# Swin window attention on one core: two window pairs at a time on TensorE, scores one chunk ahead

### What is the reference?

```python
def _swin_block(x, p, shift, rpi, amask):
    ...
    xw = _window_partition(h)
    qkv = (xw @ p['qkv_w'].T + p['qkv_b']).reshape(B_, N, 3, NH, HD).transpose(2, 0, 3, 1, 4)
    q, k, v = (qkv[0], qkv[1], qkv[2])
    attn = jnp.einsum('bhnd,bhmd->bhnm', q * SCALE, k)
    attn = attn + p['rpb'][rpi].transpose(2, 0, 1)[None]
    if shift > 0:
        ...
        attn = attn.reshape(B_ // nW, nW, NH, N, N) + amask[None, :, None]
        ...
    attn = jax.nn.softmax(attn, axis=-1)
    o = jnp.einsum('bhnm,bhmd->bhnd', attn, v).transpose(0, 2, 1, 3).reshape(B_, N, C)
    ...
```

### What does the change do?

`P` gets eight places, so that two chunks are held at once (`4 * k + g`, k the parity of the chunk). The scores run a whole chunk ahead: the iteration of chunk n computes all four S of chunk n+1. TensorE takes pairs two at a time: T T S S W W, twice, with QK of chunk n+2 first and V last. ScalarE evacuates the keys first, the queries later, and takes the exponential of pair 2 of chunk n+1 last and that of pair 3 in the next chunk's iteration. VectorE keeps its step (now a function), moved by two pairs. The prologue grows by two maxima, shifts, sums and divisions, one S and one exponential. `QK` gets a wait for the queries' evacuation, S too.

```diff
-                P = psb("P", [128, 4, NH, SLOT])
+                P = psb("P", [128, 8, NH, SLOT])
...
                             def head_keys(n, b, w, k):
                                 e.wait_ge(on["windows_staged"].sem, on["windows_staged"].at(n + 1))
-                                e.wait_ge(on["keys_evacuated"].sem, on["keys_evacuated"].at(n))
+                                e.wait_ge(on["queries_evacuated"].sem, on["queries_evacuated"].at(n))
...
                             def scores(n, g, k):
+                                e.wait_ge(on["queries_evacuated"].sem, on["queries_evacuated"].at(n + 1))
...
                                 n, b, w, k = now
-                                transposes(n, 0)
-                                scores(n, 3, k)
-                                weighted(n, 0, k)
-                                transposes(n, 1)
-                                scores(n + 1, 0, 1 - k)
                                 head_keys(*then)
-                                weighted(n, 1, k)
-                                transposes(n, 2)
-                                scores(n + 1, 1, 1 - k)
-                                weighted(n, 2, k)
-                                transposes(n, 3)
-                                scores(n + 1, 2, 1 - k)
+                                for g in (0, 2):
+                                    transposes(n, g, k)
+                                    transposes(n, g + 1, k)
+                                    scores(n + 1, g, 1 - k)
+                                    scores(n + 1, g + 1, 1 - k)
+                                    weighted(n, g, k)
+                                    weighted(n, g + 1, k)
                                 head_values(*then)
-                                weighted(n, 3, k)
                             loop_chunks(e, head, main)
...
                                 n, b, w, k = now
+                                keys(*then)
                                 evacuate(n, 0)
-                                exponentials(n, 2)
+                                exponentials(n, 3, k)
+                                evacuate(n, 1)
+                                queries(*then)
+                                exponentials(n + 1, 0, 1 - k)
                                 values(n + 1, 1 - k)
-                                exponentials(n, 3)
-                                evacuate(n, 1)
-                                head_keys(*then)
                                 evacuate(n, 2)
-                                exponentials(n + 1, 0)
-                                exponentials(n + 1, 1)
                                 evacuate(n, 3)
+                                exponentials(n + 1, 1, 1 - k)
...
                                 e.copy(tokens(b, w), slots(O[:].rearrange("c (s t) -> c s t", s=NW))).then_inc(on["outputs_evacuated"].sem, 1)
+                                exponentials(n + 1, 2, 1 - k)
                             loop_chunks(e, head, main)
...
                                 n, b, w, k = now
-
-                                for early, late in (((n, 2), (n, 1)), ((n, 3), (n, 2)),
-                                                    ((n + 1, 0), (n, 3)), ((n + 1, 1), (n + 1, 0))):
-                                    take_maxima(*early)
-                                    sum_up(*late)
-                                    shift_scores(*early)
-                                    divide(*late)
+                                for g in range(4):
+                                    step((n + 1, g, 1 - k), (n + 1, g - 1, 1 - k) if g else (n, 3, k))
                             loop_chunks(e, lambda *chunk: None, main)
```

More of the change, by code:

```diff
@@ L589, in scores, with transposes @@
                                 last.then_inc(on["scores_ready"].sem, 1)
-                            def transposes(n, g):
+                            def transposes(n, g, k):
                                 e.wait_ge(on["probs_normalised"].sem, on["probs_normalised"].at(4 * n + g + 1))
@@ L638, in _, with keys, queries @@
                             e.nop(nofuse=True).then_inc(on["probs_evacuated"].sem, 2)
-                            def head_keys(n, b, w, k):
+                            def keys(n, b, w, k):
+                                e.wait_ge(on["qk_ready"].sem, on["qk_ready"].at(n + 1))
+                                e.wait_ge(on["keys_by_head"].sem, on["keys_by_head"].at(n))
+                                e.activation(ksb[:].rearrange("c s t -> c (s t)"), QK[C:128, :], ACT.Identity,
+                                                  bias=col(f"kb{l}")).then_inc(on["keys_evacuated"].sem, 1)
+                            def queries(n, b, w, k):
                                 e.wait_ge(on["qk_ready"].sem, on["qk_ready"].at(n + 1))
@@ L657, in head, with exponentials @@
                             def head(n, b, w, k):
-                                head_keys(n, b, w, k)
+                                keys(n, b, w, k)
+                                queries(n, b, w, k)
                                 if n == 0:
                                     values(n, k)
-                            def exponentials(n, g):
+                            def exponentials(n, g, k):
                                 e.wait_ge(on["shifted"].sem, on["shifted"].at(4 * n + g + 3))
-                                e.activation(P[:, g, :, 0:WN], P[:, g, :, 0:WN], ACT.Exp).then_inc(on["exponentials_ready"].sem, 1)
+                                e.activation(P[:, 4 * k + g, :, 0:WN], P[:, 4 * k + g, :, 0:WN], ACT.Exp).then_inc(on["exponentials_ready"].sem, 1)
                             def evacuate(n, g):
-                                e.wait_ge(on["probs_transposed"].sem, on["probs_transposed"].at(4 * n + g + 5))
+                                e.wait_ge(on["probs_transposed"].sem, on["probs_transposed"].at(4 * n + g + 9))
                                 e.copy(pT[:, g % 2], T[g % 2][:, :]).then_inc(on["probs_evacuated"].sem, 1)
@@ L713, in divide, with step @@
                                 e.wait_ge(on["sums_inverted"].sem, on["sums_inverted"].at(4 * n + g + 1))
-                                e.tensor_tensor(P[:, g, :, 0:WN], P[:, g, :, 0:WN],
+                                e.tensor_tensor(P[:, 4 * k + g, :, 0:WN], P[:, 4 * k + g, :, 0:WN],
                                                 inverse[:, g % 2].unsqueeze(2).broadcast_to([128, NH, WN]), ALU.mult).then_inc(on["probs_normalised"].sem, 1)
+                            def step(early, late):
+                                take_maxima(*early[0:2])
+                                if late:
+                                    sum_up(*late)
+                                shift_scores(*early)
+                                if late:
+                                    divide(*late)
                             def main(now, then=None):
                                 if not now:
-                                    for g in range(2):
-                                        take_maxima(0, g)
-                                        shift_scores(0, g)
-                                    sum_up(0, 0)
-                                    divide(0, 0)
+                                    for g in range(4):
+                                        step((0, g, 0), (0, g - 1, 0) if g else None)
                                     return
                                 n, b, w, k = now
-                                for early, late in (((n, 2), (n, 1)), ((n, 3), (n, 2)),
-                                                    ((n + 1, 0), (n, 3)), ((n + 1, 1), (n + 1, 0))):
-                                    take_maxima(*early)
-                                    sum_up(*late)
-                                    shift_scores(*early)
-                                    divide(*late)
+                                for g in range(4):
+                                    step((n + 1, g, 1 - k), (n + 1, g - 1, 1 - k) if g else (n, 3, k))
                             loop_chunks(e, lambda *chunk: None, main)
```

31 lines of the change are left out of this document (13 added, 18 removed).

### What does the profiler show before the change?

One profiled execution on the slowest core, in us unless ns is written; L12 is line 12 of the kernel. 1 busy time (PEld: TensorE's weight loads), 2 busy tenths in 40 slices (PEclk: granted clock), 3 DMA queues, 4 the chain that ended last, 5 costly groups with the idle time before them and its releaser, 6 DMA issues. The chain is left out here.

```text
span 2555.7 us, 44194 instructions
## 1 busy us (share of the span) xinstructions
PE 2191.3 (86%) x16456; PEld 1027.9 (40%) x16456; DVE 1706.4 (67%) x3403; ACT 1229.2 (48%) x2208; POOL 852.0 (33%) x451
## 2 busy tenths in 40 slices
PE   3249999896599996785999899999999998799997
PEld 0135555443355553343333333344333333444443
DVE  5669999776599996667655545654555553487874
ACT  1146766565466664465233333333333333456564
POOL 4746666523466665323200000000000000266665
PEclk9999999897599998895999999999999999799999
DMA  0000000000000000002000000000000000000000
GB/s 25 4 0 1 0 0 0 3 1 4 1 1 0 0 0 1 4 16 60 12 1 1 1 1 1 1 1 1 1 1 1 1 1 1 1 8 12 8 12 15
DMA packets 8772, 12.82 MB, mean 5 GB/s; under 512 B 4087, under 2 KB 6188, under 8 KB 8396
## 3 DMA queue, kind: packets, MB, share of 16 engines
q1 hardware_dynamic: 8652, 11.20, 1.7%
HBM read 4.77 MB, written 3.21 MB: 3 GB/s over the span
## 5 line engine op out<-in xcount | busy, mean ns | idle before, releaser
L1299 ACT ACTIVATE pexp<-bank 128x448 f32<-128x448 f32 x672 | 330.3, 542 | 605.4 <-PE bank L1221 489.1
L551 POOL TENSOR_TENSOR kbd<-ksb,heads 64x3136 f32<-64x3136 f32 x70 | 387.4, 5534 | 256.3 <-ACT ksb L645 256.3
L1337 DVE TENSOR_REDUCE tmx<-bank 128x1 f32<-128x896 f32 x300 | 324.3, 1090 | 193.2 <-PE bank L1202 191.1
L1479 POOL TENSOR_TENSOR astat<-astat,neghalf 112x8 f32<-112x8 f32 x14 | 23.3, 1663 | 1007.0 <-DVE astat L1549 1007.0
L1244 PE MATMUL bank<-pexp,vst 128*64 128x448 f32 x1344 | 271.5, 546 | 0.1
L251 POOL TENSOR_TENSOR stat<-stat,neghalf 112x8 f32<-112x8 f32 x98 | 163.4, 1668 | 266.0 <-DVE stat L225 261.9
L587 PE MATMUL bank<-kbd,qwin 113*64 113x392 f32 x1060 | 240.0, 533 | 0.2
L697 DVE TENSOR_REDUCE mx<-bank 128x8 f32<-128x392 f32 x262 | 147.5, 563 | 89.2 <-PE bank L587 88.8
L664 ACT ACTIVATE P<-P 128x392 f32<-128x392 f32 x262 | 141.6, 541 | 128.7 <-DVE P L703 128.5
L1221 PE MATMUL bank<-qp,kno 64*128 64x448 f32 x672 | 172.5, 590 | 20.2 <-ACT pexp L1299 20.0
L1221 PE MATMUL bank<-qp,kno_late 64*128 64x448 f32 x672 | 170.7, 589 | 20.0 <-ACT pexp L1299 19.9
(11 more groups left out here) (181 smaller groups left out, 3570.3 us busy)
## 6 DMA issues: line engine op xcount, KB each, us to landing
out<-xr SPq DMA_DIRECT2D x28, 112.0 KB
kno<-kno SPq DMA_DIRECT2D x2, 784.0 KB, 7.2
kno_late<-kno_late SPq DMA_DIRECT2D x2, 784.0 KB, 8.3
px<-in_x SPq DMA_DIRECT2D x4, 196.0 KB
ew<-in_ew SPq DMA_DIRECT2D x3, 256.0 KB, 3.9
biasT<-in_ext SPq DMA_DIRECT2D x1, 704.0 KB
biasQ<-in_extq SPq DMA_DIRECT2D x1, 704.0 KB
qwin<-in_ident SPq DMA_DIRECT2D x32, 9.4 KB
```

Of the source, the lines that this page charges most:

```text
L551: e.tensor_tensor(kbd[0:C, k], ksb[:, :, 0:WN].unsqueeze(2).broadcast_to([C, NW, NH, WN]), heads[:].unsqueeze(1).unsqueeze(3).broadcast_to ...
L1299: e.activation(pexp[:, t % 8], score_bank(b, q, t)[:, 0:HALF], ACT.Exp).then_inc(on["attn_exponentials"].sem, 1)
L1337: e.tensor_reduce(out=tmx[:, s, c // 2:c // 2 + 1], in_=M[:, :, 0:HALF], axis=mybir.AxisListType.XY, op=ALU.max).then_inc(on["side_taken"] ...
```

### How fast was the old version?

| what | value |
|---|---|
| median of 3 runs | 2560.37 us (2554.53 to 2563.73) |
| the profiled execution, its own time | 2557.48 us |
| its span in the profile | 2555.7 us |
| TensorE busy (matmul) | 2191.3 us, 86% of the span |
| VectorE busy | 1706.4 us, 67% |
| ScalarE busy | 1229.2 us, 48% |
| GpSimd busy | 852.0 us, 33% |

### Faster or slower?

The kernel now needs 0.84% less time.

The changed kernel takes 2539.68 us (median of 4 runs, 2535.14 to 2541.15) against 2560.69 for the kernel before beside it (4 runs, 2554.53 to 2563.73). The ratio is 0.9916, 95% interval 0.9899 to 0.9934: 21 us faster. The forecast was faster too, with 2549 close to the middle of its range, so the direction holds, the time lies inside the range, and the gain was about twice the forecast one. The two profiles, on which the rest is worked out, differ by 17.7 us of span; the profiled execution of the change, 2541.15, is the slowest of its four.

What follows compares the result with a forecast made beforehand. A ring through VectorE, ScalarE and TensorE bounds the kernel. Loops -13.4, clears +3.6, loop ends +5.4 and prologues -3.6 sum to -8.0 us from 2557.48, giving 2549.5, set at 2549; range 2533 to 2567.

Steps and rivals of the forecast that it cites:

- The ring: TensorE and VectorE loop from S(n+1,0) over a shift, S(n+1,3), W, V, QK, T to S: 9.19 us a chunk against 9.43.
- The two steps without a row: On TensorE, W to W (0.21 to 0.36, taken 0.22) and T to T (0.44 to 0.58, taken 0.44).
- The rule on tiling modes: On TensorE, changing the tiling mode drains the engine, tiles of one mode do not: T T and W W cost no drain.
- The branch: Loop branch on TensorE, moved from between W and T to between V and QK: still 0.30 us, a quarter per chunk, 9.27.
- The prologues: Before each of three loops, the first output copy comes 0 to 1.5 us earlier, taken as 1.2: 3.6 us back.
- Clears: At both block starts, clearing the doubled P takes 1.8 us more on GpSimd, covered by nothing: 3.6 us lost.
- loop ends: At the ends of three loops VectorE finishes last, 3.4 us after the output copy instead of 1.6: 5.4 us lost.
- Rival 1: Three TensorE pauses (W to V, V to QK, QK to T) vanish: ring 8.75 to 9.05, 2523 to 2541 us; chance 0.17.
- Rival 2: On TensorE, T T and W W each pay the pause anyway: ring 9.48, 18 us worse than forecast, 2567; chance 0.13.
- Rival 3: Clock rises one chunk later in each of three loops, TensorE idling in the prologue: 16.6 us lost, 2566; chance 0.10.
- Rival 4: GpSimd takes over, keys and staging for `kbd` coming late: chunk stays about 9.43, 2563 us; chance 0.10.
- the prediction's list: Profile signs if right: copies 9.2 apart, VectorE idle 0.5, shift releasing S(n+1,3), ScalarE waiting for QK, clear 3.6, loop ending on division.

Runs made afterwards that it cites:

- QK in the gap: QK moved into TensorE's wait between T(n,2) and T(n,3), keys and queries behind the third evacuation, against the changed kernel: 2663.07 us, ratio 1.0409.
- the two pairs that differ only in the clear: Only P's unused columns cleared, against the change (2534.5 to 2539.68 us) and against V between T(n,2) and T(n,3) (2501.8 to 2501.97 us).

### Why was the prediction right, and where its sum was off?

**The ring: right, term by term.** S to maximum 0.93 (0.93 forecast), the step 2.14 (2.14), to the end of the shift 1.50 (1.50), to S(n+1,3) 0.05 (0.06), S to W 0.81 (0.81), W W to V 0.59 (0.22 + 0.36), V to QK 1.08 (1.04), QK to T 1.05 (1.11), T T to S 1.02 (0.44 + 0.58): 9.17 against 9.19. The two steps without a row came out at the low ends taken for them.

**The rule on tiling modes: the trace agrees.** T T and W W need no pause between them (1.02 and 0.59 for two), while T to S and S to W keep theirs. The Trainium skill, page "TensorEngine Tiling (Array Packing)", section Tiling Modes, says that changing the mode drains the engine and changing the tile does not; by it S to V, two groups of one mode, should be shorter than S to W, and the run with V before W shows 0.72 against 0.81.

**The branch: mis-sized.** The term was "I take the same 0.30 (bounds 0.2 and 0.45)" for the step between V and QK. Across the branch V to QK is 1.08 (721.07 to 722.15, V first), the same as inside the body (730.25 to 731.33), and the step there is 9.19 to 9.21 against 9.17: 0.02 to 0.04, below the lower bound. So 9.17 a chunk took the place of 9.27, of which some 0.07 is the branch and 0.02 the ring's own sum. 58 x 0.10 is 5.8 us, and with 0.2 lost in the third loop, where a chunk takes 9.26, it makes the 5.6 by which the loops beat their forecast: 19.0 gained, 13.4 forecast. I had moved the branch and taken its price along, without asking what is queued ahead of it. With V there, 32 matmuls, TensorE still has work when its sequencer is through the branch; with W ahead it has not, and 0.15 of 0.18 us shows between W and QK again.

**The prologues: the size right, and in block 1 the clock besides.** Forecast -1.2 each, measured -1.6 and -1.5 in the first and third, where the clock rose 2.0 and 0.8 us earlier than before, so that some tenths of these are clock as well. Part of it was not in my sum: with the keys first, the two stagings are 8.90 us apart instead of 9.61, since the keys do not wait for the queries. So the size came out right partly by luck. Block 1 gained 6.7, and its extra 5.2 us is the clock, which rose 17.3 us after the staging instead of 32.5. In the kernel with the smaller clear, whose order is the change's, it rose after 25.3, and after 25.2, 25.5 and 25.0 in the three loops of one kernel against 15.9, 16.9 and 15.8 of another that differs from it only in that clear. So the order does not fix the rise, and these 5 us are no sure part of the change's gain. In the seven kernels with the new order it came after 15.5 to 17.5 or after 25.0 to 25.5 us, and the late rise, after some 32, is seen only in the old order (block 1 before and with the larger P, block 0 with keys first); whether the new order rules it out stays open. Each of these kernels was profiled once; what a second profile of one kernel would show was not tried.

**Clears and loop ends: right.** +3.4 against 3.6, each 1.7. The loop ends, +1.8 and +1.6 where 1.8 each was forecast, close on VectorE's last division: in block 0 it ends at 487.95, 3.25 us after the last output copy, for which 3.4 was taken:

```profile
487.39 0.56 DVE L714 TENSOR_TENSOR P<-P,bank 128x392 f32<-128x392 f32 x1
```

The +4.3 behind the third loop holds the third of these, about 1.7, and some 2.6 of the later stages. The larger P alone shows 2.6 there as well, with an unchanged loop end, so I take it for scatter; that was not settled.

In sum: -19.0 in the loops, +3.4 clears, -4.6 prologues at about the same clock, -5.2 clock, +5.1 loop ends, +2.6 later, which is -17.7. Without the clock it is -12.5, against the -8.0 of the prediction's sum.

**The rivals.** Rival 1 (the pauses go) did not come: every pause between groups of unlike shape is there. Rival 2 (T T and W W keep their pauses, a ring of 9.48, or 9.47 as its terms add up) is refuted by T T and W W themselves; the 36 us that undoing the twos costs are mostly waits for ScalarE. Rival 3 had the right lever and the wrong sign: the time of the rise is worth up to 5 us a loop, and here it came early. Rival 4 had 1.1 us to spare by the sum, and has 1.16 in the trace; moving QK back by half a chunk sets it off.

**What the run after shows of the prediction's list.** Copies 9.17 apart (9.2), VectorE idle 0.44 before one maximum (0.5), S(n+1,3) released by a shift, ScalarE idle 1.06 before the keys for QK, the clear at 3.52 us (3.6): all as listed.

### What carries over to other kernels?

Add up a ring from start-to-start times of neighbouring groups, and then look in it for work that could stand where an engine of the ring waits anyway: V, moved into a wait of 0.50 us, took the chunk from 9.17 to VectorE's floor of 8.56 and gave the version that beats both kernels, 2502 us. When a branch or any other fixed cost moves, price it by what will be queued ahead of it in the new place, not by what it cost in the old one. And before a few us at the start of a stage are put down to an edit, look at when the clock rose there.

### What did the runs show of the hardware that I had not expected?

- A chunk with the loop's branch is longer by 0.24 us (block 0) to 0.4 (block 1) where TensorE has the branch between W and T, by 0.18 where it is between W and QK, and by 0.02 to 0.04 where V's 32 matmuls stand ahead of it and nothing in the ring waits for ScalarE.
- On ScalarE an evacuation starts 0.71 us after the keys' start and 0.59 after the queries', though the two last 0.69 and 0.68: a duration alone does not price an instruction there, the step to the next one's start does.
- At a loop's start the clock rises to 2.4 GHz some 16 to 18, 25 or 32 us after the first staging, in kernels that differ little or not at all in the order of TensorE's work there, and 8 us more at 1.2 GHz cost 2.3 to 2.8 us (the two pairs that differ only in the clear).
- With TensorE waiting 1.75 us in every chunk (QK in the gap), the granted clock fell to 0.50 again and again inside the loop, for a mean of 0.95.
